# AdaLN attention and MLP layer: prologue reordered (k's and v's weights first, transposes of signs and gate arithmetic placed later)

## Chip, core and metric

The kernel runs on one core of a Trainium2 chip. The metric is the device time of one execution in microseconds (us), the median of the runs shown. The engines are PE (TensorE, with PEld for its weight loads), DVE (VectorE), ACT (ScalarE), POOL (GpSimd) and SP (SyncE, which only issues DMAs here).

## What is computed

The reference, cut to what matters. B = 16 sequences of 256 tokens with 128 features, 16 query heads, 4 key/value heads, 64 wide:

```python
mod = (silu(c) @ wmod).reshape(16, 6, 1, 128)
sa, ca, ga, sb, cb, gb = (mod[:, i] for i in range(6))
ga = (2 * (ga >= 0) - 1) * maximum(abs(ga), 0.25)      # gb likewise
h = layernorm(x) * (1 + ca) + sa
q, k, v = h @ Wq, h @ Wkv[:, :256], h @ Wkv[:, 256:]
q, k = q * cos + rotate_half(q) * sin, k * cos + rotate_half(k) * sin
x = x + ga * (softmax(q @ k.T / 8) @ v @ Wo + bo)
h = layernorm(x) * (1 + cb) + sb
bw = mean(abs(w), axis=1, keepdims=True) * sign(w)     # for w1 and w2
x = x + gb * (gelu(h @ bw1.T + b1) @ bw2.T + b2)
```

## The kernel before

All weights and all 16 sequences stay in SBUF. Products that need more than the PE's one-pass float32 format are split into a high and a low part (`w_hi`, `w_lo`, `h_hi`, `h_lo`, `q_hilo`, `probs_hi`, `probs_lo`), so that one product is several matmuls.

The attention runs as a software pipeline over sequences. `attention_steps` emits a **prologue** (step -1: q, k, v and the row maxima of sequence 0, and no attention), then step 0 (attention of sequence 0 beside q, k, v of sequence 1), then steps 1 to 15, most of them in a loop of two, then a tail in which the MLP of all sequences starts. Each engine runs its own queue in program order; semaphores tie them together. Inside a step there are 8 **slots**, and the table `SLOTS` says by hand what stands in each and in which order: `S0`, `S1` are the score matmuls of the slot's pair of heads, `m` are parts of the product with v, `xT`, `qkv`, `kt`, `qt`, `s`, `mT`, `bc`, `yT`, `zT` are "units" that each fill one of four PSUM banks `unit_ps`, and `stats`, `rstd`, `norm` are the next sequence's layernorm. The same table orders PE, ACT, DVE and POOL. Those parts whose data does not exist yet are left out in the prologue and step 0.

What the change and the prediction speak of:

- **DMA order** (SP, lines 398 to 413): c, x of sequence 0, wmod, Wq, Wkv, the cos and sin tables, biases, w1, w2, the other x, Wo. `wq_in` counts both Wq (16) and Wkv (32).
- **Modulation**: DVE makes silu(c); PE transposes it into `o_ps[0]` (L862); ACT copies it to `c_t` (L550); PE multiplies it by wmod (L866); DVE copies the result to `mod` and adds 1 to two of its six parts (L721, L724); ACT uses it to scale the transposed, normalised x into `h_t` (L564), and PE can start q, k, v (L911 to L913) after `h_hi` and `h_lo`.
- **Weight split**: ACT writes `w_hi` in one instruction over all 1536 columns (L548), DVE writes `w_lo` (L716). On ACT, L548 stands ahead of L550.
- **Rotation** of q and k: for each of the six `qkv` units DVE makes two products (L748, L750), POOL adds them into `rot_sum` (L501), ACT rounds the sum to `qk_rot` (L600), POOL subtracts to get the low part (L505). Then PE transposes by `kt` and `qt` units (L926), ACT evicts them: `k_hi`, `k_lo` (L577, L579) and `q_hilo` (L582). PE's scores for row maxima are the `s` units (L937), reduced by DVE (L758); `mT` transposes the maxima (L941) when all of a quarter are there, ACT copies them (L589), and SP carries them to `q_him` by DMA (L425), for which the scores (L972, L974) wait.
- **Signs** (`signs()` on ACT and PE): sign(w1) and sign(w2) by ACT (L610, L611), 8 transposes by PE into `score_ps` (L1008, L1010), two evictions by ACT (L613, L614). They stand behind slot `SIGNS_AT = 4` of the prologue, on ACT behind `select` (L606) and behind a wait for the gates (`mod_steps` of 8).
- **Gates and scale factors** (`gates()`, `alphas()` on DVE, L787 to L806): 14 instructions behind slot 4 of the prologue. Ten of them are on 128x16 tiles, and most wait for the one ahead:

```python
dve.tensor_scalar(gate_sign[:, :], mod[:, k, :], 0.0, 2.0, ALU.is_ge, ALU.mult)
dve.scalar_tensor_tensor(gate_abs[:, :], mod[:, k, :], -1.0, mod[:, k, :], ALU.mult, ALU.max).then_inc(mod_steps, 1)
dve.wait_ge(mod_steps, 4 * n + 1)
dve.tensor_scalar(gate_abs[:, :], gate_abs[:, :], 0.25, None, ALU.max).then_inc(mod_steps, 1)
```

- The first units of a step share banks with earlier ones: `qkv` of (0, 1), in slot 5, takes the bank of `kt0` and waits in the prologue until ACT has read that one (`k_lo`); `qt0` takes the bank of `kt1`.

Of the kernel before, what the change touches and what calls it, by code (L numbers as in the profile page):

```python
# [35 lines left out]
P = 128  # L36
# [92 lines left out]
SIGNS_AT = 4  # L129
# [133 lines left out]
def adaln_layer(nc, x, wq, wkv, wo, bo, w1, b1, w2, b2, c, wmod, cos, sin, out):  # L263
    ctx = ExitStack()
    with ctx:
# [70 lines left out]
        sign1 = probs[0][:, 0, :, :].rearrange("p h (k d) -> p (h k) d", k=2)  # L336
        sign2 = probs[0][:, 1, :, :].rearrange("p h i -> p (h i)")
# [21 lines left out]
        x0_in, x_in, wq_in, wo_in, rope_in = sem("x0_in"), sem("x_in"), sem("wq_in"), sem("wo_in"), sem("rope_in")  # L359
# [183 lines left out]
        def _(act):  # L543
# [95 lines left out]
            def step(st):  # L639
# [466 lines left out]
```

## Time and profile before

| | us |
|---|---|
| runs | 711.74, 713.76, 713.30 |
| median | 713.3 |
| the profiled execution | 712.71, its span 710.9 |
| PE busy | 672.1 (95% of the span) |
| DVE, ACT, POOL busy | 515.1, 551.4, 430.6 |
| mean granted TensorE clock | 0.978 |

The profile is of one execution. Times in it count from the first instruction. "Idle before" in brackets is how long the engine waited before an instruction and what released it. Matmuls are pipelined and their ends are modelled, so busy times of PE overlap a little and are upper bounds. The granted clock is a share of TensorE's full speed: 1.00 is 2.4 GHz, 0.50 is 1.2 GHz.

### The profile page before, as it was taken

How to read it: one execution, taken by the hardware profiler on the slowest of the kernel's cores; microseconds unless marked ns; L12 is line 12 of the kernel's file. 1: busy time of each engine (PE TensorE's matmuls, PEld its weight loads, DVE VectorE, ACT ScalarE, POOL GpSimd, SP SyncE). 2: the span in 40 equal slices, each digit the busy share in tenths (PEclk: the TensorE clock that was granted, in tenths of full speed). 3: DMA queues.
4: the chain of work that ended last, by engine and by line, in shares of the span. 5: the costliest groups of instructions: out<-in, count | busy, mean ns of one | idle time of the engine just before them, and what ended most of it. 6: DMA issues, size and time to landing. Idle time of an engine off the chain costs nothing.

```text
span 710.9 us, 13528 instructions
## 1 busy us (share of the span) xinstructions
PE 672.1 (95%) x3733; PEld 523.1 (74%) x3733; DVE 515.1 (72%) x1195; ACT 551.4 (78%) x1148; POOL 430.6 (61%) x397
## 2 busy tenths in 40 slices
PE   3488999999999999999999999999999999997897
PEld 3366777777878787878777777778777878666786
DVE  5556787887777777777787878777777777657673
ACT  3558887878788788878788878787887878766586
POOL 0447675867767676858576758577676768452110
PEclk9679999999999999999999999999999999998999
DMA  8011111111111111110201111111101111100111
GB/s 239 13 31 31 33 33 32 32 34 31 28 30 22 31 31 32 29 33 16 46 17 31 31 32 31 31 31 31 30 18 32 31 34 32 33 17 9 31 38 45
DMA packets 31580, 24.75 MB, mean 35 GB/s; under 512 B 16688, under 2 KB 26944, under 8 KB 31552
## 3 DMA queue, kind: packets, MB, share of 16 engines
q1 hardware_dynamic: 31552, 24.40, 16.3%
q8 instruction: 14, 0.23, 0.1%
q14 instruction: 14, 0.11, 0.1%
HBM read 4.47 MB, written 2.10 MB: 9 GB/s over the span
## 4 chain that ended last, share of the span: by engine, by line
PE 89%; DVE 3%; ACT 2%; issue 1%; POOL 1%; DMA 1%; SPq 0%; DVEq 0%; POOLq 0%
PE o_ps L999 15%; PE o_ps L989 11%; PE unit_ps L937 9%; PE score_ps L972 8%; PE score_ps L974 8%; PE unit_ps L926 8%; PE unit_ps L953 8%; PE o_ps L1054 4%; PE unit_ps L911 3%; PE unit_ps L912 3%; PE unit_ps L913 3%; PE unit_ps L947 2%; PE unit_ps L941 2%; DVE o_t L763 1%; PE unit_ps L1032 1%
## 5 line engine op out<-in xcount | busy, mean ns | idle before, releaser
L515 POOL TENSOR_TENSOR probs_lo<-probs,probs_hi 128x512 fp32r<-128x512 f32 x160 | 202.4, 1284 | 72.5 <-ACT probs_hi L651 72.5
L758 DVE TENSOR_REDUCE w_all<-unit_ps 128x2 f32<-128x512 f32 x256 | 166.0, 685 | 51.9 <-PE unit_ps L937 50.4
L501 POOL TENSOR_TENSOR rot_sum<-rot_a,rot_b 128x512 f32<-128x512 f32 (+1 forms) x96 | 104.8, 1098 | 106.7 <-DVE rot_b L750 106.5
L648 ACT ACTIVATE probs<-score_ps 128x512 f32<-128x512 f32 x256 | 150.5, 588 | 20.6 <-PE score_ps L974 18.0
L505 POOL TENSOR_TENSOR qk_rot<-rot_sum,qk_rot 128x512 fp32r<-128x512 f32 (+1 forms) x96 | 105.1, 1102 | 36.0 <-ACT qk_rot L600 36.0
L937 PEld LDWEIGHTS unit_ps<-k_hi,q_hilo 128*128 128x128 f32 x512 | 89.1, 192 | 42.8 <-issue 18.5
L937 PE MATMUL unit_ps<-k_hi,q_hilo 128*128 128x256 f32 x512 | 118.3, 319 | 2.1 <-ACT q_hilo L582 1.6
L972 PE MATMUL score_ps<-q_hilo,k_hi 128*128 128x512 f32 x256 | 113.4, 443 | 1.6 <-DMA q_him<-neg_max_t 1.6
L926 PEld LDWEIGHTS unit_ps<-ident_r,qk_rot 128*128 128x128 f32 x640 | 102.0, 194 | 16.9 <-issue 4.6
L926 PE MATMUL unit_ps<-ident_r,qk_rot 128*128 128x128 f32 x640 | 109.7, 263 | 4.5 <-POOL qk_rot L505 4.2
L763 DVE TENSOR_TENSOR o_t<-o_un,unit_ps 64x256 f32<-64x256 f32 x248 | 103.5, 417 | 5.7 <-PE unit_ps L947 1.3
L974 PE MATMUL score_ps<-q_him,k_lo 65*128 65x512 f32 x256 | 102.0, 398 | 0.0
L989 PE MATMUL o_ps<-probs,v_whole 128*65 128x512 f32 x192 | 98.1, 592 | 0.0
L651 ACT ACTIVATE probs_hi<-score_ps 128x512 fp32r<-128x512 f32 x160 | 94.1, 588 | 0.0
L582 ACT ACTIVATE q_hilo<-unit_ps 128x512 fp32r<-128x512 f32 x128 | 76.2, 596 | 8.5 <-PE unit_ps L926 8.3
L657 ACT ACTIVATE o_un<-o_ps 65x512 f32<-65x512 f32 x128 | 74.3, 581 | 1.9 <-PE o_ps L999 1.0
L748 DVE TENSOR_TENSOR rot_a<-unit_ps,cos_sb 128x512 f32<-128x512 f32 (+1 forms) x96 | 57.2, 596 | 24.0 <-PE unit_ps L941 16.8
L972 PEld LDWEIGHTS score_ps<-q_hilo,k_hi 128*128 128x128 f32 x256 | 48.8, 191 | 16.9 <-issue 9.3
L999 PE MATMUL o_ps<-probs_hi,v_hi 128*65 128x512 f32 x160 | 60.3, 395 | 0.0
L999 PE MATMUL o_ps<-probs_hi,v_lo 128*65 128x512 f32 x160 | 59.8, 411 | 0.0
L953 PE MATMUL unit_ps<-o_t,wo_sb 128*128 128x128 f32 x480 | 59.4, 277 | 0.0
L600 ACT ACTIVATE qk_rot<-rot_sum 128x512 fp32r<-128x512 f32 (+1 forms) x96 | 52.3, 561 | 8.5 <-POOL rot_sum L501 8.5
(119 smaller groups left out, 1128.7 us busy)
## 6 DMA issues: line engine op xcount, KB each, us to landing
q_him<-q_hilo SPq DMA_DIRECT2D x64, 256.0 KB
out_x<-w_all SPq DMA_DIRECT2D x16, 128.0 KB, 1.8
xa<-in_L_attn_x SPq DMA_DIRECT2D x3, 640.0 KB, 7.6
q_him<-neg_max_t SPq DMA_DIRECT2D x64, 4.0 KB
w_all<-in_L_attn_Wq SPq DMA_DIRECT2D x1, 512.0 KB, 4.4
w_sb<-in_L_ffn_w SPq DMA_DIRECT2D x2, 256.0 KB, 2.9
wo_sb<-in_L_attn_Wo SPq DMA_DIRECT2D x1, 512.0 KB, 7.8
sums<-o_un SPq DMA_DIRECT2D x32, 8.0 KB, 2.1
```

What stands on the lines that cost most here:

```text
L505: pool.tensor_tensor(low, total, high.bitcast(F32), ALU.subtract).then_inc(rot_ready, 1)
L515: pool.tensor_tensor(probs_lo[s % 2][:, jc, :, :], probs[s % 2][:, jc, :, :], probs_hi[s % 2][:, jc, :, :].bitcast(F32), ALU.subtract).the ...
L648: ins = act.activation(probs[s % 2][:, jc, :, :].rearrange("p h i -> p (h i)"), score_ps[jc][:, :], ACT.Exp, scale=SCALE)
L758: dve.tensor_reduce(neg_max[u[1] // 4][:, first:first + C], ps[:, :].rearrange("p (c j) -> p c j", c=C), AX.X, ALU.max, negate=True).then_ ...
L763: ins = dve.tensor_tensor(o_t[h * DH:h * DH + DH, u[1], :], o_un[0:DH, u[1], h, :], ps[h * DH:h * DH + DH, 0:N], ALU.mult)
L926: ins = pe.matmul(ps[:, part * P:(part + 1) * P], qk_rot[:, ch, first + h, :, :].rearrange("p t d -> p (t d)"), ident_r[:, :], start=True, ...
L937: ins = pe.matmul(ps[:, ch * N:(ch + 1) * N], q_hilo[par][:, h, ch * P:(ch + 1) * P], k_hi2[par][:, g, :], start=True, stop=True)
L953: ins = pe.matmul(ps[:, own], wo_sb[:, s, :], o_t[:, s, own], start=s == 0, stop=s == PAIRS - 1)
L972: pe.matmul(ps[:, :], k_hi2[par][:, g, js], q_hilo[par][:, hs, :].rearrange("p h i -> p (h i)"), start=True, stop=False)
L974: pe.matmul(ps[:, :], k_lo1[par][:, g, js], q_him[s // 2 % 2][:, s % 2 * 2:s % 2 * 2 + 2, :].rearrange("p h i -> p (h i)"), start=False, s ...
L989: ins = pe.matmul(o_ps[i][0:DH + 1, :], v_whole[par][:, jc, g, :], probs[i][:, jc, :, :].rearrange("p h i -> p (h i)"), start=jc == 0, sto ...
L999: ins = pe.matmul(o_ps[i][0:DH + 1, :], v[par][:, jc, g, :], p[i][:, jc, :, :].rearrange("p h i -> p (h i)"), start=part == 0, stop=part == 5)
```

## The change

1. SP loads Wkv ahead of Wq, with a semaphore for each. ACT writes `w_hi` in two instructions, k's and v's 512 columns first, and `c_t` between the two; DVE splits `w_lo` in the same way. PE waits for the second part of `w_lo` at its third `qkv` unit.
2. On ACT, `ident_r` and the two `select` copies move to the front, where ACT waits for Wkv. The 512-column memset of DVE (L718) moves behind `mod`'s additions.
3. ACT takes the signs behind slot 2 of the prologue, without the wait for the gates, into `probs[1]` instead of `probs[0]`. PE transposes them at the end of the prologue, into the banks `o_ps`; ACT evicts them as its first work of step 0. PE waits for these evictions at the first product with v, where it waited at the start of step 0.
4. DVE takes the gates and scale factors behind slot 3 of step 0 instead of behind slot 4 of the prologue.

```diff
-SIGNS_AT = 4
+SIGNS_AT, GATES_AT = 2, 3
...
-        sign1 = probs[0][:, 0, :, :].rearrange("p h (k d) -> p (h k) d", k=2)
-        sign2 = probs[0][:, 1, :, :].rearrange("p h i -> p (h i)")
+        sign1 = probs[1][:, 0, :, :].rearrange("p h (k d) -> p (h k) d", k=2)
+        sign2 = probs[1][:, 1, :, :].rearrange("p h i -> p (h i)")
...
+            sp.dma_start(w_all[:, INNER:WIDE], wkv).then_inc(wkv_in, 16)
             sp.dma_start(w_all[:, 0:INNER], wq).then_inc(wq_in, 16)
-            sp.dma_start(w_all[:, INNER:WIDE], wkv).then_inc(wq_in, 16)
...
-            act.wait_ge(wq_in, 32)
-            act.activation(w_hi[:, :], w_all[:, :], ACT.Copy).then_inc(w_hi_ready, 1)
+            act.wait_ge(ident_ready, 1)
+            act.activation(ident_r[:, :], ident[:, :], ACT.Copy).then_inc(ident_r_ready, 1)
+            for half in range(2):
+                act.activation(select[32 * half:32 * half + 32, :, :],
+                               ident[0:32, 0:PAIRS].unsqueeze(2).broadcast_to([32, PAIRS, DH]), ACT.Copy).then_inc(select_ready, 1)
+            act.wait_ge(wkv_in, 16)
+            act.activation(w_hi[:, INNER:WIDE], w_all[:, INNER:WIDE], ACT.Copy).then_inc(w_hi_ready, 1)
             act.wait_ge(c_t_ps, 1)
             act.activation(c_t[:, :], o_ps[0][:, 0:B], ACT.Copy).then_inc(c_t_ready, 1)
+            act.wait_ge(wq_in, 16)
+            act.activation(w_hi[:, 0:INNER], w_all[:, 0:INNER], ACT.Copy).then_inc(w_hi_ready, 1)
             act.wait_ge(mod_shifts, 1)
-
-            act.wait_ge(ident_ready, 1)
-            act.activation(ident_r[:, :], ident[:, :], ACT.Copy).then_inc(ident_r_ready, 1)
...
             def signs():
...
-                act.wait_ge(mod_steps, 8)
                 act.wait_ge(ffw_in, 32)
                 act.activation(sign1[:, :, :], w1_sb[:, :, :], ACT.Sign).then_inc(signs_ready, 1)
                 act.activation(sign2[:, :], w2_sb[:, :], ACT.Sign).then_inc(signs_ready, 1)
+
+            def signs_transposed():
+
                 act.wait_ge(sign_ps, 1)
-                act.activation(s1t[:, :, :], score_ps[0][:, :].rearrange("p (k f) -> p k f", k=KF), ACT.Copy).then_inc(signs_t_ready, 1)
-                act.activation(s2t[:, :, :], score_ps[1][:, :].rearrange("p (k f) -> p k f", k=KF), ACT.Copy).then_inc(signs_t_ready, 1)
+                act.activation(s1t[:, :, :], o_ps[0][:, :].rearrange("p (k f) -> p k f", k=KF), ACT.Copy).then_inc(signs_t_ready, 1)
+                act.activation(s2t[:, :, :], o_ps[1][:, :].rearrange("p (k f) -> p k f", k=KF), ACT.Copy).then_inc(signs_t_ready, 1)
...
             def step(st):
+                if st.number == 0:
+                    signs_transposed()
...
+                    if st.number == 0 and s == PAIRS - 1:
+                        act.wait_ge(mod_steps, 8)
...
-                    if st.number == -1 and s == SIGNS_AT:
+                    if st.number == 0 and s == GATES_AT:
                         gates()
                         alphas()
...
+                    if st.number == -1 and (ch, n) == QKV_ORDER[2]:
+                        pe.wait_ge(w_lo_ready, 2)
...
                 if part == 0:
+                    if st.number == 0 and s == 1:
+                        pe.wait_ge(signs_t_ready, 2)
...
-                    pe.wait_ge(signs_t_ready, 2)
...
-                    if st.number == -1 and s == SIGNS_AT:
+                    if st.number == -1 and s == PAIRS - 1:
                         signs()
```

PE at the end of the prologue. Before, the last `mT` and `qt` units are followed at once by the first scores:

```order
L941 MATMUL unit_ps<-ident,w_all 128x128 [waits max_ready]
L926 MATMUL unit_ps<-ident_r,qk_rot 128x128 [waits max_t_ready]
L926 MATMUL unit_ps<-ident_r,qk_rot 128x128 x3
L972 MATMUL score_ps<-q_hilo,k_hi 128x512 [waits signs_t_ready,k_lo_ready,wo_in,q_him_in0,select_ready,consts_ready]
L974 MATMUL score_ps<-q_him,k_lo 128x512
```

In the changed kernel (its lines are some 12 further on: L953 is L941 of before, L938 is L926, L984 and L986 are L972 and L974):

```order
L953 MATMUL unit_ps<-ident,w_all 128x128 [waits max_ready]
L938 MATMUL unit_ps<-ident_r,qk_rot 128x128 [waits max_t_ready]
L938 MATMUL unit_ps<-ident_r,qk_rot 128x128 x3
L1022 MATMUL o_ps<-ident,probs 128x128 [waits signs_ready]
L1022 MATMUL o_ps<-ident,probs 128x128 x3
L1024 MATMUL o_ps<-ident,probs 128x128 x4
L984 MATMUL score_ps<-q_hilo,k_hi 128x512 [waits k_lo_ready,wo_in,q_him_in0,select_ready,consts_ready]
L986 MATMUL score_ps<-q_him,k_lo 128x512
```

The 8 transposes of signs came in here. Before, they stood ahead of the `qkv` unit (0, 1).

DVE in slots 3 and 4 of step 0. Before, four reductions of row maxima (heads 12 to 15) are followed by the next layernorm's statistics:

```order
L750 TENSOR_TENSOR rot_b<-unit_ps,sin_sb 128x512
L758 TENSOR_REDUCE w_all<-unit_ps 128x2 [waits unit_full] x4
L682 BN_STATS stats<-xa 128x6 x2
L685 MEMSET pause 128x1 [waits ln_stats]
L687 BN_AGGR mean_var<-stats 128x2 x2
L690 TENSOR_SCALAR var_eps<-mean_var 128x2 [waits ln_aggr]
```

In the changed kernel:

```order
L768 TENSOR_REDUCE w_all<-unit_ps 128x2 [waits unit_full] x2
L797 TENSOR_SCALAR gate_sign<-mod 128x16 [waits bias_in]
L798 SCALAR_TENSOR_TENSOR gate_abs<-mod 128x16
L801 TENSOR_SCALAR gate_abs<-gate_abs 128x16 [waits mod_steps]
L803 SCALAR_TENSOR_TENSOR mod<-gate_sign,gate_abs 128x16 [waits mod_steps]
L807 TENSOR_SCALAR ga_bo<-mod,bo_sb 128x16 [waits mod_steps]
...
L812 TENSOR_REDUCE alpha<-w_sb 128x4 [waits ffw_in]
L813 TENSOR_REDUCE alpha<-w_sb 128x1
L815 TENSOR_SCALAR alpha<-alpha 128x4 [waits alpha_raw]
L816 TENSOR_SCALAR gb_alpha<-mod,alpha 128x16
L768 TENSOR_REDUCE w_all<-unit_ps 128x2 [waits unit_full] x2
```

The 14 instructions of gates and scale factors (the five left out are the same five for the second gate) now stand between the reductions of heads 12, 13 and those of heads 14, 15.

## Rows read from the trace of the kernel before

**Rows 1.** The page, section 4: the chain that ended last, by engine.

```profile
PE 89%; DVE 3%; ACT 2%; issue 1%; POOL 1%; DMA 1%; SPq 0%; DVEq 0%; POOLq 0%
```

**Rows 2.** Stretches of 1 us: stretch, length, engines' busy us, PEclk, DMA share, GB/s.

```profile
20.00:21.00 1.00, 0.00 (x0) 0.00 (x0) 1.00 (x3) 0.28 (x1) 0.86 (x2) 0.77 0.00 0
34.00:35.00 1.00, 0.97 (x8) 0.83 (x7) 1.00 (x2) 0.44 (x1) 0.00 (x0) 0.90 0.00 0
...
47.00:48.00 1.00, 1.00 (x7) 1.00 (x6) 0.50 (x2) 1.00 (x3) 0.00 (x0) 0.57 0.00 0
```

**Rows 3.** Timeline, the start: start us, busy us, instruction, [idle before <-releaser].

```profile
7.06 0.26 PE L862 MATMUL o_ps<-ident,probs 16*128 16x16 f32 x1 [7.06 <-DVE probs L712]
7.40 1.48 ACT L548 ACTIVATE w_hi<-w_all 128x1536 fp32r<-128x1536 f32 x1 [4.72 <-DMA w_all<-in_L_attn_Wkv]
8.79 0.17 ACT L550 ACTIVATE c_t<-o_ps 128x16 f32<-128x16 f32 x1
...
9.00 2.74 PE L866 MATMUL o_ps<-c_t,probs 128*128 128x16 f32 x12 [1.69 <-ACT c_t L550]
...
12.36 0.31 ACT L554 ACTIVATE ident_r<-ident 128x128 fp32r<-128x128 f32 x1 [3.41 <-DVE mod L724]
12.58 0.55 ACT L564 ACTIVATE h_t<-unit_ps,mod 128x256 f32<-128x256 f32 x1
```

**Rows 4.** Timeline, middle of the prologue, ACT and PE.

```profile
24.06 0.63 ACT L600 ACTIVATE qk_rot<-rot_sum 128x512 fp32r<-128x512 f32 x1 [1.47 <-POOL rot_sum L501]
...
25.80 0.59 ACT L579 ACTIVATE k_lo<-unit_ps 64x512 fp32r<-64x512 f32 x1
...
29.50 0.63 ACT L610 ACTIVATE probs<-w_sb 128x512 f32<-128x512 f32 x1
...
32.32 0.78 PE L911 MATMUL unit_ps<-w_hi,h_hi 128*128 128x512 f32 x1
```

**Rows 5.** The chain that ended last, in order of time: start us, us, what.

```profile
30.70 1.12 PE score_ps L1008 x4
31.82 0.85 PE score_ps L1010 x4
...
40.94 1.85 DMA q_him<-neg_max_t
...
42.93 0.77 PE score_ps L972
```

**Rows 6.** Timeline, end of the prologue, PE.

```profile
40.97 1.12 PE L926 MATMUL unit_ps<-ident_r,qk_rot 128*128 128x128 f32 x4 [0.36 <-ACT neg_max_t L589]
```

**Rows 7.** Timeline, DVE: first instruction of the second gate, last scale factor.

```profile
28.53 0.17 DVE L787 TENSOR_SCALAR gate_sign<-mod 128x16 f32<-128x16 f32 x1
...
30.75 0.23 DVE L806 TENSOR_SCALAR gb_alpha<-mod,alpha 128x16 f32<-128x16 f32 x1
```

**Rows 8.** Timeline, slots 3 to 5 of step 0, DVE, PE and POOL.

```profile
61.30 0.69 DVE L758 TENSOR_REDUCE w_all<-unit_ps 128x2 f32<-128x512 f32 x1 [1.25 <-PE unit_ps L937]
62.70 1.29 DVE L758 TENSOR_REDUCE w_all<-unit_ps 128x2 f32<-128x512 f32 x2 [0.71 <-PE unit_ps L937]
...
66.57 0.50 PE L911 MATMUL unit_ps<-w_hi,h_hi 128*128 128x512 f32 x1 [1.15 <-ACT k_lo L579]
...
67.01 1.29 POOL L505 TENSOR_TENSOR qk_rot<-rot_sum,qk_rot 128x512 fp32r<-128x512 f32 x1
```

**Rows 9.** Timeline, step 2, POOL and DVE.

```profile
146.07 2.54 POOL L515 TENSOR_TENSOR probs_lo<-probs,probs_hi 128x512 fp32r<-128x512 f32 x2
...
146.29 1.09 DVE L778 CAST recip_hi<-recip 128x16 fp32r<-128x16 f32 x1
147.42 1.22 DVE L780 TENSOR_TENSOR recip_lo<-recip,recip_hi 128x16 fp32r<-128x16 f32 x1
```

**Rows 10.** Two stretches of step 0, columns as in Rows 2 (PE, PEld, DVE, ACT, POOL).

```profile
64.65:74.09 9.44, 7.26 (x39) 5.18 (x38) 5.52 (x11) 9.29 (x20) 7.53 (x7) 1.00 0.02 3
60.80:68.30 7.50, 6.35 (x35) 4.77 (x34) 3.76 (x9) 7.38 (x15) 7.50 (x8) 1.00 0.17 35
```

More of the change, by code:

```diff
@@ L356, in ff1_half @@
             return unit_ps[(2 * n + k // 2) % 3][:, k % 2 * N:(k % 2 + 1) * N]
-        x0_in, x_in, wq_in, wo_in, rope_in = sem("x0_in"), sem("x_in"), sem("wq_in"), sem("wo_in"), sem("rope_in")
+        x0_in, x_in, wkv_in, wq_in, wo_in, rope_in = (
+            sem("x0_in"), sem("x_in"), sem("wkv_in"), sem("wq_in"), sem("wo_in"), sem("rope_in"))
         c_in, wmod_in, ffw_in, bias_in = sem("c_in"), sem("wmod_in"), sem("ffw_in"), sem("bias_in")
@@ L603, in signs @@
             def signs():
-                for half in range(2):
-                    act.activation(select[32 * half:32 * half + 32, :, :],
-                                   ident[0:32, 0:PAIRS].unsqueeze(2).broadcast_to([32, PAIRS, DH]), ACT.Copy).then_inc(select_ready, 1)
-                act.wait_ge(mod_steps, 8)
                 act.wait_ge(ffw_in, 32)
@@ L713, in _ @@
             normalise_tokens(1, 0)
-            dve.wait_ge(w_hi_ready, 1)
-            dve.tensor_tensor(w_lo[:, :], w_all[:, :], w_hi[:, :].bitcast(F32), ALU.subtract).then_inc(w_lo_ready, 1)
-            dve.wait_ge(w_lo_ready, 1)
-            dve.memset(w_all[:, 2 * FF:WIDE], 0.0).then_inc(neg_max_zero, 1)
+            for n, cols in enumerate((slice(INNER, WIDE), slice(0, INNER))):
+                dve.wait_ge(w_hi_ready, n + 1)
+                dve.tensor_tensor(w_lo[:, cols], w_all[:, cols], w_hi[:, cols].bitcast(F32), ALU.subtract).then_inc(w_lo_ready, 1)
             dve.wait_ge(mod_ps, 1)
@@ L725, in _ @@
             ins.then_inc(mod_shifts, 1)
+            dve.wait_ge(w_lo_ready, 1)
+            dve.memset(w_all[:, 2 * FF:WIDE], 0.0).then_inc(neg_max_zero, 1)
             def unit(st, place, u):
@@ L1007, in signs @@
                 for k in range(KF):
-                    pe.transpose(score_ps[0][:, k * P:(k + 1) * P], sign1[:, k, :], ident[:, :])
+                    pe.transpose(o_ps[0][:, k * P:(k + 1) * P], sign1[:, k, :], ident[:, :])
                 for k in range(KF):
-                    ins = pe.transpose(score_ps[1][:, k * P:(k + 1) * P], sign2[:, k * P:(k + 1) * P], ident[:, :])
+                    ins = pe.transpose(o_ps[1][:, k * P:(k + 1) * P], sign2[:, k * P:(k + 1) * P], ident[:, :])
                 ins.then_inc(sign_ps, 1)
```

## The prediction

> **What bounds the kernel now.** I read the chain that ended last first: PE carries 89% of the span [rows 1], so a stretch without PE work moves the end one for one, and in the steady part nothing else does. The change touches the first 75 us only, so I read the timeline of that part, engine by engine, and the 1-us stretches for the granted clock. The reader is to see four things.
>
> At the start ACT stands in front: the 16 columns that become c_t are ready when L862 ends at 7.32, but ACT is then busy with the 1536-column w_hi until 8.8 [rows 3]. In the middle PE has nothing to do: k_lo of the first kt unit is done at 26.39, which is all that qkv (0, 1) needs for its bank, yet it starts at 32.32, since ACT takes the signs at 29.50 behind k_hi, k_lo, select and the gates, and PE's queue has the eight transposes in front [rows 4, 5]. The clock is at its lower level of 1.2 GHz for much of this: it falls in the 21st microsecond, is up at 34.2 for some 3 us, and rises for good at 47.9, after PE worked from 30.70 and from 42.93 on [rows 2, 5]. In step 0 POOL is busy 7.50 of 7.50 us from 60.80 to 68.30 [rows 10], just where DVE now gets the gates.
>
> **Part 1: Wkv first, c_t and ident_r earlier.** ACT can copy c_t at 7.4 instead of 8.79: k's and v's third of w_hi costs about a third of 1.48, and Wkv, issued one place earlier, lands before the 7.40 that the wait now shows. Then L866 starts 1.4 earlier. ident_r stood between mod and h_t: ACT starts it at 12.36 and h_t at 12.58, another 0.2. Sum **-1.6** [rows 3]. The rest of w_hi and w_lo, and the memset, lie under L866's 2.74 us and the h_t chain; they would show only if they were over a microsecond longer. Select and ident_r cost nothing where they go: ACT waits there 4.72 us for the weights.
>
> **Part 2: signs out of the middle.** ACT takes the two signs (1.2 us by L610) in the 1.47 us that it waits for rot_sum ahead of L600 [rows 4]; hidden, and if that gap closed, at most 1.2 us would come back. qkv (0, 1) then starts when k_lo is done: 26.39 - 1.6 = 24.8, not 32.32. That is **-7.5** with part 1 in it. qt0 needs k_lo of kt1, 1.8 later, so it starts 0.4 later relative to qkv (0, 1); the chain of the rotation behind qkv hides that. From there the chain to the first scores has waits on DVE, POOL, ACT and a DMA of 1.85 us [rows 5], and keeps its length.
>
> **Part 3: transposes at the end of the prologue.** The maxima's DMA would let the scores start at 42.79 - 7.5 = 35.3. PE ends its last qt at 42.09 - 7.5 = 34.6 [rows 6], then does 8 transposes, at the lower clock 0.85 for four [rows 5], to 36.3. The first score matmul ended at 43.70 and now ends 0.43 behind them (a step of 512 columns at 1.2 GHz), at 36.7: **-7.0** at this point. The two evictions (1.2 us) delay ACT's first exponential, but what PE does next (maxima of four heads, the next x) does not wait for it, and ACT had an idle stretch longer than that ahead of its next instruction; if this cover were gone, at most 1.2 us would come back. PE now has no hole before the scores, so the clock may rise a little sooner relative to the work; DVE's four reductions there bound that to 0.5; I take 0.2. Gain so far **7.2**, bounds 6.6 and 7.5.
>
> **Part 4: gates and scale factors in step 0.** In the prologue they took about 3.3 us of DVE with POOL idle, 2.45 of it from the second gate on [rows 7]. In their new place, three numbers matter. First, an instruction of DVE that has two SBUF inputs or is a copy or scalar operation from SBUF to SBUF does not run beside one of POOL: a cast of 16 columns takes 1.09 us and the subtraction behind it 1.22, each just as long as what is left of a POOL instruction of 1.27, while the same forms take 0.17 elsewhere [rows 9]. The reductions from PSUM keep their 0.6 to 0.7. The ten gate instructions are such forms, nearly all waiting for one another. The reduction of head 13 ends at 61.99 [rows 8]. From there each gate instruction waits for one boundary of POOL's row; counted back from its end at 68.30 in steps of 1.25 they are 62.1, 63.3, 64.6, 65.8, 67.1 and 68.3 [rows 8, 10], for the first six. Then POOL stops, since its next work (rstd) waits for DVE's own statistics. Counting from the sixth on, the uncontended time to the last scale factor is 30.98 - 28.70 = 2.3 [rows 7], so DVE is free at 70.6, and heads 14 and 15 are reduced at 71.9, not 63.99 [rows 8].
>
> Second, PE's transpose of the last maxima (L941), at 64.65 before, waits for them, and PE's queue holds scores, qkv and products with v behind it: PE stands from about 64.8 to 72.0. Up to 74.09, where it met DVE, PE had 7.26 us of work at most in this stretch [rows 10]; in steps of 0.23 per 512 columns, 6.7. At 72.0 + 6.7 = 78.7 it is 4.6 late; with 7.26, 5.2. DVE's own chain to that point starts 7.9 late but no longer waits some 3 us for POOL's rstd, which makes it about 4.8 late, so it does not add. From there PE is dense and the delay passes on whole.
>
> Third, the clock. After an idle stretch of 2 us it fell once [rows 2], so after 7 us I take it as fallen; it came back after 3.5 us of work (30.70 to 34.2) and after 4.9 (42.93 to 47.9) [rows 2, 5]. Each costs half: 1.7 to 2.5, and I take **1.9**, some of it lying beside waits. Cost **6.5**, bounds 4.6 and 7.7.
>
> On which of the ten instructions wait: scalar_tensor_tensor appears in no row beside a busy POOL. If its four were free, six instructions would still wait and the end would be 0.5 earlier. The Trainium skill (GPSIMD Engine Reference, section 8, Key points) says that GpSimd shares its SBUF interfaces with VectorE and contends with instructions in a 2-port mode or with two SBUF inputs, which takes in this form; by the page the cost stands at 6.5, by the measured forms alone at 6.0.
>
> **Sum**: -7.2 + 6.5 = -0.7 on the profiled execution's 712.7. On the median, 713.3, that gives **712.6**. The runs shown spread over 2.0 us, and a measurement can tell some 0.3%, 2.1 us, from no change.
>
> **Rivals.**
> - *DVE does not pay for POOL.* The gates cost 3.3 us; heads 14 and 15 are reduced at 66.6. PE waits 2 us instead of the 1.15 that it waits now for k_lo, and the 0.8 goes into the later wait for a DMA: cost 0 to 0.8, so about **706.8**. For it: only 16 columns per instruction. Against: rows 9, where 16 columns wait a whole POOL instruction, again and again. Chance 0.2.
> - *Half of the cost comes*: POOL's row in step 0 is shorter or shifted in the new timing, or PE keeps its clock. Cost 4, time **710**. Chance 0.08.
> - *The clock stays down.* It was low from 20.5 to 34.2, 13.7 us, since PE's work came in pieces [rows 2]. In step 0, PE behind the 7-us hole is fed by DVE and ACT that are late too. Then the clock costs 6.8 instead of 1.9, and the time is **717.5**. It decides from about 10 us of low clock on. Against it: the scores, the qkv unit and the products with v wait ready, so PE should be dense. The Trainium skill (TensorE: Matmul & The Clock Gate, Part 1) calls the ramp less than 1% of a typical kernel's span; 1% here would be 7.1, an estimate with which the sum would be 717.8. Chance 0.1.
>
> **How the numbers follow.** Forecast 0.62, own range 710.6 to 714.6 (gain and cost at their bounds, not all at once). A sixth of that lies below 711.2: 0.10. Faster by over 0.3%: 0.20 + 0.08 + 0.10 = 0.38. Slower by over 0.3% (above 715.4): 0.10. Within: 0.52. The range 706.0 to 714.8 takes in the first two rivals and leaves out the third.
>
> **What would show it.** L866's successor starting at about 7.6; qkv (0, 1) near 24.8; the first scores near 36.5; no gap on ACT ahead of the signs. In step 0, some 7 us earlier than here: gate instructions of about 1.2 us each, five or six of them; POOL idle for some 3 us ahead of rstd; PE idle for about 7 us ahead of the last maxima's transpose, and a granted clock of 0.5 for 3 to 5 us behind it. Gate instructions of 0.17 us would prove the first rival; a clock low for 10 us the third. If the first scores start later than 38, my part 2 or 3 is wrong.

## The result and the profile after

The changed kernel takes **710.68 us** (median of 11 runs, 709.22 to 712.00); the kernel before, run beside it on the same chip, 712.35 (11 runs, 710.74 to 714.13). The ratio is 0.9974 with a 95% interval of 0.9961 to 0.9986: 1.9 us faster, by the interval 1.0 to 2.8. That is 0.26%, within the 0.3% that the prediction called no difference, though the interval reaches 0.39%, and inside its range; its own narrower range, 710.6 to 714.6, holds the time by less than 0.1 us. The point forecast was 1.9 us too high, of which 0.9 lies in the three runs it was set on (713.3 against 712.35 here). The profiled execution took 710.61 us with a span of 708.8, against 712.71 and 710.9 before. Both sides of the sum came, the gain larger and the cost smaller than forecast: at the reduction of head 13 in step 0 the kernel is 8.2 us ahead, at 71.6 it is 2.5 us ahead, and at the end of the span 2.1.

The page of the changed kernel, section 4, the chain that ended last by engine. PE still carries nine tenths of the chain [rows 1], and DVE's share of it has grown from 3% to 5%:

```profile
PE 90%; DVE 5%; ACT 2%; POOL 1%; issue 1%; DVEq 0%; POOLq 0%
```

The timeline of the changed kernel (start us, busy us, instruction, idle before and releaser), the places of the prologue that answer to [rows 3 to 6]. L556 is the copy of `c_t`, L876 the product with wmod, L611 and L612 the signs, L923 the first product of q, k, v, L938 the transposes of `kt` and `qt`, L1022 and L1024 those of the signs, L984 the scores:

```profile
6.16 0.63 ACT L554 ACTIVATE w_hi<-w_all 128x512 fp32r<-128x512 f32 x1 [2.15 <-DMA w_all<-in_L_attn_Wkv]
...
7.35 0.18 ACT L556 ACTIVATE c_t<-o_ps 128x16 f32<-128x16 f32 x1 [0.56 <-PE o_ps L872]
...
7.58 2.74 PE L876 MATMUL o_ps<-c_t,probs 128*128 128x16 f32 x12 [0.27 <-ACT c_t L556]
...
20.87 0.61 ACT L611 ACTIVATE probs<-w_sb 128x512 f32<-128x512 f32 x1
...
22.43 0.63 ACT L605 ACTIVATE qk_rot<-rot_sum 128x512 fp32r<-128x512 f32 x1 [0.43 <-POOL rot_sum L502]
...
24.82 0.80 PE L923 MATMUL unit_ps<-w_hi,h_hi 128*128 128x512 f32 x1 [1.76 <-ACT k_lo L584]
...
33.47 0.66 PE L938 MATMUL unit_ps<-ident_r,qk_rot 128*128 128x128 f32 x4 [0.36 <-ACT neg_max_t L594]
...
34.44 0.60 PE L1024 MATMUL o_ps<-ident,probs 128*128 128x128 f32 x4
35.44 0.47 PE L984 MATMUL score_ps<-q_hilo,k_hi 128*128 128x512 f32 x1 [0.40 <-DMA q_him<-neg_max_t]
```

ACT now waits for PE, not PE for ACT, ahead of `c_t`; the product with wmod is 1.42 us earlier. The signs fit into ACT's wait for `rot_sum`, of which 0.43 is left of 1.47. The `qkv` unit (0, 1) starts at 24.82, 7.5 earlier. The eight transposes take about 1.1 us, and the scores still wait 0.40 for the DMA of the maxima: they are 7.49 us earlier than before.

The granted clock of the changed kernel, in stretches (stretch, length, busy us of PE, PEld, DVE, ACT, POOL, PEclk, DMA share, GB/s):

```profile
32.00:33.00 1.00, 1.00 (x4) 0.37 (x2) 0.58 (x2) 0.00 (x0) 0.00 (x0) 0.51 0.70 139
...
60.00:61.00 1.00, 0.00 (x0) 0.00 (x0) 0.90 (x5) 0.18 (x1) 0.09 (x1) 0.64 0.00 0
61.00:67.00 6.00, 3.32 (x9) 2.47 (x10) 4.61 (x16) 1.83 (x4) 0.70 (x1) 0.50 0.02 2
```

It rises at 33.0 and stays up to 60.3, where before it rose at 34.2, fell again, and rose for good only at 47.9 [rows 2]. At 60.3 it falls once more, in PE's new hole, and it is back at 67.1.

The timeline of the changed kernel in slots 3 and 4 of step 0, DVE, POOL and PE, the place that answers to [rows 8]. L768 reduces the maxima, L797 to L816 are the gates and scale factors, L516 and L506 POOL's row, L953 the transpose of the last maxima, L949 the products where PE meets DVE again:

```profile
52.61 2.56 POOL L516 TENSOR_TENSOR probs_lo<-probs,probs_hi 128x512 fp32r<-128x512 f32 x2
...
53.13 0.69 DVE L768 TENSOR_REDUCE w_all<-unit_ps 128x2 f32<-128x512 f32 x1 [1.27 <-PE unit_ps L949]
...
53.73 0.20 DVE L797 TENSOR_SCALAR gate_sign<-mod 128x16 f32<-128x16 f32 x1
...
53.86 0.16 DVE L798 SCALAR_TENSOR_TENSOR gate_abs<-mod 128x16 f32<-128x16 f32 x1
...
54.05 1.16 DVE L801 TENSOR_SCALAR gate_abs<-gate_abs 128x16 f32<-128x16 f32 x1
...
55.25 1.22 DVE L803 SCALAR_TENSOR_TENSOR mod<-gate_sign,gate_abs 128x16 f32<-128x16 f32 x1
...
58.82 1.31 DVE L798 SCALAR_TENSOR_TENSOR gate_abs<-mod 128x16 f32<-128x16 f32 x1
58.84 1.25 POOL L506 TENSOR_TENSOR qk_rot<-rot_sum,qk_rot 128x512 fp32r<-128x512 f32 x1
...
60.16 0.17 DVE L801 TENSOR_SCALAR gate_abs<-gate_abs 128x16 f32<-128x16 f32 x1
...
62.25 1.28 DVE L768 TENSOR_REDUCE w_all<-unit_ps 128x2 f32<-128x512 f32 x2
...
63.68 0.45 PE L953 MATMUL unit_ps<-ident,w_all 128*128 128x128 f32 x1 [7.04 <-DVE w_all L768]
...
64.49 0.70 POOL L489 TENSOR_TENSOR rstd<-var_eps,minus_half 128x2 f32<-128x2 f32 x1 [4.40 <-DVE var_eps L698]
...
71.63 0.40 PE L949 MATMUL unit_ps<-k_hi,q_hilo 128*128 128x256 f32 x2
```

The last reduction before the gates starts at 53.13, against 61.30: 8.17 us ahead. Five gate instructions take 1.16 to 1.31 us (the two left out of the fence are 1.19 and 1.30). L801 starts at 54.05 and ends at 55.21, with POOL's pair; the second L798 ends at 60.13, with POOL's L506 at 60.09; from 60.16 on, with POOL idle, the same forms take 0.17. Heads 14 and 15 are reduced from 62.25 to 63.53, and PE stands 7.04 us. The same product where PE meets DVE stands in the kernel before at:

```profile
74.09 0.50 PE L937 MATMUL unit_ps<-k_hi,q_hilo 128*128 128x256 f32 x2 [0.19 <-DVE w_all L758]
```

### The profile page after: what moved, and what is told of

It reads as the page before. It is cut to its first block, busy times and chain, and to the rows that moved or that the text cites. A ratio compares the mean times of both kernels' runs of the same rounds, so it can differ in the third digit from the quotient of the medians.

```text
span 708.8 us, 13529 instructions
## 1 busy us (share of the span) xinstructions
PE 673.6 (95%) x3733; PEld 523.7 (74%) x3733; DVE 519.5 (73%) x1196; ACT 551.8 (78%) x1149; POOL 430.2 (61%) x397
## 4 chain that ended last, share of the span: by engine, by line
PE 90%; DVE 5%; ACT 2%; POOL 1%; issue 1%; DVEq 0%; POOLq 0%
PE o_ps L1013 15%; PE o_ps L1003 11%; PE unit_ps L949 9%; PE score_ps L984 9%; PE unit_ps L938 8%; PE score_ps L986 8%; PE unit_ps L965 8%; PE o_ps L1068 4%; PE unit_ps L923 3%; PE unit_ps L924 3%; PE unit_ps L925 3%; PE unit_ps L959 2%; PE unit_ps L953 2%; DVE o_t L773 1%; DVE w_all L768 1%
## 5 line engine op out<-in xcount | busy, mean ns | idle before, releaser
L516 POOL TENSOR_TENSOR probs_lo<-probs,probs_hi 128x512 fp32r<-128x512 f32 x160 | 202.1, 1283 | 71.9 <-ACT probs_hi L657 71.8
L768 DVE TENSOR_REDUCE w_all<-unit_ps 128x2 f32<-128x512 f32 x256 | 166.4, 686 | 51.7 <-PE unit_ps L949 50.2
L506 POOL TENSOR_TENSOR qk_rot<-rot_sum,qk_rot 128x512 fp32r<-128x512 f32 (+1 forms) x96 | 105.1, 1102 | 36.6 <-ACT qk_rot L605 36.6
L949 PEld LDWEIGHTS unit_ps<-k_hi,q_hilo 128*128 128x128 f32 x512 | 88.8, 191 | 40.6 <-issue 17.6
L949 PE MATMUL unit_ps<-k_hi,q_hilo 128*128 128x256 f32 x512 | 118.1, 318 | 0.4 <-ACT q_hilo L587 0.4
L938 PEld LDWEIGHTS unit_ps<-ident_r,qk_rot 128*128 128x128 f32 x640 | 102.0, 194 | 17.9 <-issue 4.4
L938 PE MATMUL unit_ps<-ident_r,qk_rot 128*128 128x128 f32 x640 | 110.3, 264 | 4.7 <-POOL qk_rot L506 4.0
L984 PE MATMUL score_ps<-q_hilo,k_hi 128*128 128x512 f32 x256 | 113.0, 441 | 0.4 <-DMA q_him<-neg_max_t 0.4
L986 PE MATMUL score_ps<-q_him,k_lo 65*128 65x512 f32 x256 | 101.6, 397 | 0.0
L984 PEld LDWEIGHTS score_ps<-q_hilo,k_hi 128*128 128x128 f32 x256 | 48.8, 191 | 15.7 <-issue 9.1
```

The source lines that it names most:

```text
L506: pool.tensor_tensor(low, total, high.bitcast(F32), ALU.subtract).then_inc(rot_ready, 1)
L516: pool.tensor_tensor(probs_lo[s % 2][:, jc, :, :], probs[s % 2][:, jc, :, :], probs_hi[s % 2][:, jc, :, :].bitcast(F32), ALU.subtract).the ...
L768: dve.tensor_reduce(neg_max[u[1] // 4][:, first:first + C], ps[:, :].rearrange("p (c j) -> p c j", c=C), AX.X, ALU.max, negate=True).then_ ...
L938: ins = pe.matmul(ps[:, part * P:(part + 1) * P], qk_rot[:, ch, first + h, :, :].rearrange("p t d -> p (t d)"), ident_r[:, :], start=True, ...
L949: ins = pe.matmul(ps[:, ch * N:(ch + 1) * N], q_hilo[par][:, h, ch * P:(ch + 1) * P], k_hi2[par][:, g, :], start=True, stop=True)
L984: pe.matmul(ps[:, :], k_hi2[par][:, g, js], q_hilo[par][:, hs, :].rearrange("p h i -> p (h i)"), start=True, stop=False)
```

## The experiments

The theory: the change gains about 7 us in the prologue, of which part 1 is 1.6; and it pays most of it back because dependent DVE instructions each wait for the end of a POOL instruction in slot 3 of step 0, PE stands behind them, and the clock falls. The rivals: DVE does not pay for POOL, and the gain itself is small; or the clock is the main cost. A ratio is always to the kernel before, run on the same chip.

### Part 4 alone

The kernel before, with only the gates and scale factors moved; ACT waits for them at the end of step 0 instead of in the prologue.

```diff
-SIGNS_AT = 4
+SIGNS_AT, GATES_AT = 4, 3
...
-                    if st.number == -1 and s == SIGNS_AT:
+                    if st.number == 0 and s == GATES_AT:
                         gates()
                         alphas()
```

> Part 4 alone on the kernel before: gates and scale factors behind slot 3 of step 0, nothing else moved. Theory (each gate instruction waits for the end of a POOL instruction, PE stands some 7 us ahead of the last maxima's transpose, then works at 1.2 GHz for some us): slower than before by 5.7 us (4.6 to 6.5), gate instructions of about 1.2 us. Rival (only the 3.3 us of DVE work count, most of them under other waits): slower by 0 to 1 us.

Measured: 718.37 us (5 runs) beside 712.66, ratio 1.0077 (1.0064 to 1.0090): **5.7 us slower**, 4.6 to 6.4. The timeline of this kernel, DVE and PE in step 0:

```profile
62.79 1.16 DVE L792 TENSOR_SCALAR gate_abs<-gate_abs 128x16 f32<-128x16 f32 x1
...
67.69 1.18 DVE L792 TENSOR_SCALAR gate_abs<-gate_abs 128x16 f32<-128x16 f32 x1
...
72.21 0.45 PE L942 MATMUL unit_ps<-ident,w_all 128*128 128x128 f32 x1 [6.84 <-DVE w_all L759]
```

Five waits again (the three left out take 1.22, 1.19 and 1.24) and the same hole, without anything of the prologue. The place of the gates alone makes the kernel slower, and the rival that DVE doesn't pay is out.

### All but part 4

The changed kernel with gates and scale factors back behind slot 4 of the prologue.

```diff
-                    if st.number == 0 and s == GATES_AT:
+                    if st.number == -1 and s == 4:
                         gates()
                         alphas()
```

> The changed kernel with part 4 undone: gates and scale factors back behind slot 4 of the prologue, ACT not waiting for them. Theory: no hole of PE in step 0; in exchange DVE's 3.3 us now lie ahead of the rotation of qkv (0, 1), which starts about 2.7 us later; 8.2 - 2.7 = 5.5 us faster than before, 706.8. Rival (the expected gain was lost elsewhere, not in the gates): no faster than the changed kernel, 710.7 or more.

Measured: 708.90 us (5 runs), ratio 0.9943 (0.9930 to 0.9956): 4.1 us faster than before by the ratio, 1.4 us less than the 5.5 that was expected. The timeline of this kernel, DVE in the prologue:

```profile
26.08 0.17 DVE L797 TENSOR_SCALAR gate_sign<-mod 128x16 f32<-128x16 f32 x1
...
29.58 0.69 DVE L758 TENSOR_TENSOR rot_a<-unit_ps,cos_sb 128x512 f32<-128x512 f32 x1 [0.21 <-PE unit_ps L949]
```

With `qkv` (0, 1) ready by 26.5, the gates now stand ahead of its rotation, which starts at 29.58 instead of 26.51. The scores start at 39.05 instead of 35.44, and 3.9 earlier than before, which is about the gain measured. So the old place is no longer free once `qkv` (0, 1) comes early; but slot 3 of step 0 is dearer still, by 2.2 us.

### Gates and scale factors where DVE waits anyway

Both in the prologue, the gates behind the first `h_lo`, the scale factors behind the statistics.

```diff
                     dve.tensor_tensor(h_lo[0][:, :], h_t[:, :], h_hi[0][:, :].bitcast(F32), ALU.subtract).then_inc(h_lo_ready, 1)
+                    if st.number == -1:
+                        gates()
...
                             statistics(st.count(1, 1, 2), 0 if st.number == B - 2 else st.batch(2))
+                            if st.number == -1:
+                                alphas()
...
-                    if st.number == 0 and s == GATES_AT:
-                        gates()
-                        alphas()
```

> Gates behind the first h_lo of the prologue, where DVE waits 2.5 us for PE and ACT and POOL is idle; scale factors behind the statistics, where DVE waits for POOL's rstd. Theory: both are hidden, the whole gain of parts 1 to 3 is left: 8.2 us faster than before, 704.2 (703.5 to 705.5), gate instructions of 0.17 us. Rival (the gain of 8 us at the middle of step 0 is given back later anyway, by waits further on): 706 to 709.

Measured: **704.40 us** (4 runs, 704.18 to 706.19), ratio 0.9891 (0.9875 to 0.9907), 7.8 us faster than before. The timeline of this kernel, DVE's first gate instruction and last scale factor, and the longest wait of PE from 36 to 66:

```profile
12.48 0.17 DVE L799 TENSOR_SCALAR gate_sign<-mod 128x16 f32<-128x16 f32 x1
...
22.41 1.31 DVE L818 TENSOR_SCALAR gb_alpha<-mod,alpha 128x16 f32<-128x16 f32 x1
...
58.17 0.50 PE L924 MATMUL unit_ps<-w_hi,h_hi 128*128 128x512 f32 x1 [1.19 <-ACT k_lo L584]
```

Ten gate instructions take 1.8 us in all (12.48 to 14.25), while POOL is idle and DVE waits for `v_hi`. The one that meets POOL, at 22.41, waits 1.31 us, and nobody waits for it. The hole is gone. Against the kernel with the gates in their old place (0.9943) this one is 3.7 us faster. Part 4 costs the changed kernel about 6 us (ratios 0.9974 and 0.9891: 0.0083 of 712.5 is 5.9), as it cost the kernel before 5.7.

### Work for PE in the hole: behind the wait, and ahead of it

To price the clock by itself, PE gets transposes of the identity, which nothing reads, into a free score bank. First 56 of them in the unit of the last maxima, behind its wait for a unit bank:

```diff
                 if kind == "mT":
+                    if st.number == 0 and u[1] == 3:
+                        pe.wait_ge(probs_ready, 9)
+                        for n in range(56):
+                            pe.transpose(score_ps[0][:, n % 4 * P:(n % 4 + 1) * P], ident[:, :], ident[:, :])
                     pe.wait_ge(max_ready, st.count(16, 4 * (u[1] + 1), ahead(u)))
```

> The changed kernel with 56 transposes of the identity (about 6 us of PE work) in PE's hole, ahead of the last maxima's transpose in step 0; nothing reads them. Theory: the granted clock stays at 1.00 through the hole, and the 3.4 us at 0.50 behind it go: 1.5 to 1.7 us faster than the changed kernel, about 709.1. Rival (the lower clock lay beside waits on DVE and cost nothing): the same as the changed kernel, 710.7.

Measured: 715.76 us (6 runs), ratio 1.0045 (1.0030 to 1.0061): 5 us slower than the changed kernel, not faster. The timeline of this kernel, PE:

```profile
62.70 8.28 PE L955 MATMUL score_ps<-ident 128*128 128x128 f32 x56 [6.14 <-DVE w_all L768]
70.82 0.27 PE L957 MATMUL unit_ps<-ident,w_all 128*128 128x128 f32 x1
```

The experiment missed its aim. The unit waits first for its bank, whose reader is the late reduction itself, so the transposes ran behind the hole. It still measured something: PE's work from there on is 7.1 us later and runs at full clock from the start, and the kernel 5.1 us slower. Work put on PE here passes to the end, as the prediction assumed, and the 2.0 between the two is what the higher clock gave back. Then 70 of them ahead of that wait, from 56.5 on:

```diff
                         if w[0] == "part":
+                            if st.number == 0 and w[1] == ("mT", 3):
+                                pe.wait_ge(probs_ready, 9)
+                                for n in range(70):
+                                    pe.transpose(score_ps[0][:, n % 4 * P:(n % 4 + 1) * P], ident[:, :], ident[:, :])
                             unit(st, PLACE[w[1]], *w[1:])
```

> As e4, but the transposes (70, about 6 us at full clock) stand ahead of PE's wait for the bank, so that they fill the hole itself. Theory: the granted clock stays at 1.00 from 35 us on, and the 3.4 us of work at 0.50 take 1.7: about 1.5 us faster than the changed kernel, 709.1. Rival (the low clock lies beside waits on DVE): 710.7.

Measured: 709.34 us (6 runs) beside 712.72, ratio 0.9953 (0.9941 to 0.9965), 1.5 us less than the changed kernel by the ratios. The timeline of this kernel, PE, and its stretches:

```profile
56.47 7.80 PE L1082 MATMUL score_ps<-ident 128*128 128x128 f32 x70
64.11 0.27 PE L953 MATMUL unit_ps<-ident,w_all 128*128 128x128 f32 x1
...
70.47 0.48 PE L949 MATMUL unit_ps<-k_hi,q_hilo 128*128 128x256 f32 x2
```

```profile
60.00:64.00 4.00, 4.00 (x39) 4.00 (x37) 3.86 (x13) 0.20 (x1) 0.14 (x1) 1.00 0.00 0
64.00:68.00 4.00, 4.00 (x24) 3.23 (x23) 2.74 (x11) 3.20 (x8) 1.47 (x2) 1.00 0.02 3
```

The hole is filled, the clock stays at its upper level, and the work behind it, though it starts 0.43 later (64.11 for 63.68), is done sooner: from the transpose of the last maxima to the place where PE meets DVE again it takes 6.36 us (64.11 to 70.47), and 7.95 in the changed kernel (63.68 to 71.63). This prices the clock at 1.6 us; by the ratios it is 1.5 plus that 0.43, 1.9, though the intervals of the two ratios overlap a little. Of the 6 us that part 4 costs, then, not quite two belong to the clock and about four to the standing itself.

### One number: slot 0 instead of slot 3

```diff
-SIGNS_AT, GATES_AT = 2, 3
+SIGNS_AT, GATES_AT = 2, 0
```

> The changed kernel with gates and scale factors behind slot 0 of step 0, where DVE waits 1.9 us for PE and POOL is idle for 3.9 us. Theory: gate instructions of 0.17 us, the next reduction about 1.4 us later, no hole: 704.5 to 706. Rival (3.3 us more of DVE's work in step 0 cost the same wherever they stand): 710.7.

Measured: 704.45 us (4 runs, 703.99 to 705.61), ratio 0.9887 (0.9871 to 0.9903). The timeline of this kernel, DVE, first gate instruction and the reduction behind the last scale factor, and POOL:

```profile
39.27 0.17 DVE L797 TENSOR_SCALAR gate_sign<-mod 128x16 f32<-128x16 f32 x1
...
41.29 1.28 POOL L516 TENSOR_TENSOR probs_lo<-probs,probs_hi 128x512 fp32r<-128x512 f32 x1 [3.96 <-ACT probs_hi L657]
...
42.65 0.68 DVE L768 TENSOR_REDUCE w_all<-unit_ps 128x2 f32<-128x512 f32 x1
```

The 14 instructions take 3.4 us here, not 8.5: the forms that took 1.16 to 1.31 in slot 3 take 0.17 to 0.23, since POOL is idle up to 41.29. Only the last but one meets POOL, at 42.26, and takes 0.33 instead of 0.17. PE waits for DVE 0.25 us at most from 36 to 66. The same code in the same step is as good as in the prologue. What costs is slot 3, not step 0.

### Gates early, scale factors in slot 3

```diff
                     dve.tensor_tensor(h_lo[0][:, :], h_t[:, :], h_hi[0][:, :].bitcast(F32), ALU.subtract).then_inc(h_lo_ready, 1)
+                    if st.number == -1:
+                        gates()
...
                     if st.number == 0 and s == GATES_AT:
-                        gates()
                         alphas()
```

> The ten gate instructions early in the prologue as in e3, the four of the scale factors behind slot 3 of step 0 as in the changed kernel. Theory: the two reductions (1.2 us) and two waits for POOL put heads 14 and 15 about 3 us later, PE stands for some 1.3 us ahead of the last maxima's transpose, which takes the place of its 1.2 us wait for k_lo: 704.4 to 705.5. Rival (what costs is that DVE's order is broken at this place, not the ten waits): 707 or more.

Measured: 704.92 us (4 runs), ratio 0.9889 (0.9874 to 0.9905). The timeline of this kernel, DVE in slot 3, and PE's transpose of the last maxima:

```profile
53.73 0.68 DVE L814 TENSOR_REDUCE alpha<-w_sb 128x4 f32<-128x512 f32 x1
...
55.12 1.34 DVE L818 TENSOR_SCALAR gb_alpha<-mod,alpha 128x16 f32<-128x16 f32 x1
```

```profile
57.79 0.30 PE L954 MATMUL unit_ps<-ident,w_all 128*128 128x128 f32 x1 [1.18 <-DVE w_all L770]
```

Two reductions of 512 columns from SBUF (0.68 each) don't wait beside the busy POOL, one operation on 16 columns does. DVE spends 2.6 us here, PE waits 1.18, and the time is the same as without: a single wait is hidden, since those 1.18 us take the place of the 1.19 that PE waits for `k_lo` in the kernel with all of part 4 early. It is the chain of the gates, each waiting in turn, that PE can't cover.

### Part 1 alone

The kernel before with Wkv first, the two halves of `w_hi` and `w_lo`, `ident_r` ahead and `c_t` between; signs, transposes and gates stay.

```diff
...
-            act.wait_ge(wq_in, 32)
-            act.activation(w_hi[:, :], w_all[:, :], ACT.Copy).then_inc(w_hi_ready, 1)
...
+            act.wait_ge(wkv_in, 16)
+            act.activation(w_hi[:, INNER:WIDE], w_all[:, INNER:WIDE], ACT.Copy).then_inc(w_hi_ready, 1)
             act.wait_ge(c_t_ps, 1)
             act.activation(c_t[:, :], o_ps[0][:, 0:B], ACT.Copy).then_inc(c_t_ready, 1)
+            act.wait_ge(wq_in, 16)
+            act.activation(w_hi[:, 0:INNER], w_all[:, 0:INNER], ACT.Copy).then_inc(w_hi_ready, 1)
...
```

> Part 1 alone on the kernel before: Wkv first, w_hi and w_lo in two pieces with c_t between, ident_r ahead. Theory: q, k, v start 1.6 us earlier, and the chain through POOL to the gates and signs passes it on: 1.6 us faster than before (1.2 to 1.8). Rival (the weights' landing or the x load decides later): 0 to 0.5 us faster.

Measured: 711.20 us (9 runs) beside 712.72, ratio 0.9974 (0.9963 to 0.9986), 1.9 us by the ratio and 1.5 by the medians. The timeline of this kernel has the first scores 1.61 earlier than [rows 5], the same as the first `qkv`:

```profile
41.32 0.77 PE L978 MATMUL score_ps<-q_hilo,k_hi 128*128 128x512 f32 x1 [0.84 <-DMA q_him<-neg_max_t]
```

Part 1 alone is as fast as the whole change: parts 2 to 4 together were worth nothing that can be told. Parts 2 and 3 were not run by themselves; how the rest of the gain divides between them is read from the traces.

### A warm clock in the prologue

The kernel with gates early again, twice: once as it was, once with 36 and 12 transposes of the identity, which nothing reads, in two stretches in which PE waits, ahead of the first `kt` and of `qkv` (0, 1).

```diff
                         if w[0] == "part":
+                            idle = {("kt", 0): 36, ("qkv", 0, 1): 12}.get(w[1], 0) if st.number == -1 and w[2] == 0 else 0
+                            for n in range(idle):
+                                pe.transpose(score_ps[0][:, n % 4 * P:(n % 4 + 1) * P], ident[:, :], ident[:, :])
                             unit(st, PLACE[w[1]], *w[1:])
```

> e3 with transposes of the identity in PE's two idle stretches of the prologue, 36 ahead of the first kt unit and 12 ahead of qkv (0, 1); nothing reads them. Theory: the granted clock, which e3 has at 0.50 from 21 to 34 us, stays at 1.00, and the links of the chain that PE carries there (two qkv units, the maxima's products, together some 3 us at 0.50) halve: 1 to 2 us faster than e3, 702.4 to 703.4. Rival (the chain there belongs to ACT and POOL, and the fillers are in its way): 704.4 or more.

> e3 again, on the same chip as e9, so that the two can be set side by side. Both theories: 704.4, as in its first runs.

Measured: 705.00 us with the transposes (4 runs, 704.35 to 705.43, ratio 0.9888, 0.9871 to 0.9904), 705.78 without (4 runs, 704.55 to 706.17, ratio 0.9892, 0.9876 to 0.9909), beside 713.25 of the kernel before, all on another chip than the first runs of the kernel with gates early. No gain can be told. The stretches of the kernel with transposes:

```profile
25.00:30.00 5.00, 3.06 (x19) 2.33 (x19) 3.09 (x6) 3.43 (x7) 2.34 (x3) 0.96 0.02 5
30.00:35.00 5.00, 4.58 (x17) 3.76 (x18) 2.58 (x4) 0.67 (x2) 1.85 (x2) 0.50 0.26 53
```

And its timeline, PE:

```profile
24.89 0.50 PE L924 MATMUL unit_ps<-w_hi,h_hi 128*128 128x512 f32 x1 [1.29 <-ACT k_lo L584]
...
35.60 0.78 PE L985 MATMUL score_ps<-q_hilo,k_hi 128*128 128x512 f32 x1
```

The clock is up to 29.6, and PE's pieces are half as long up to there, but each starts when ACT lets it, after waits of 1.29, 0.89 and 0.82 us: `qkv` (0, 1) at 24.89 as in the changed kernel, the scores at 35.60. PE, its pieces now short, was busy 3.06 us from 25 to 30, and at 29.6 the clock fell; it was back at 36.5. So the low stretch was moved and not removed: the first trace of the kernel without the transposes has it from 22.0 to 32.2 (not from 21 to 34, as the expectation says). Shown is that up to 29.6 the prologue's chain belongs to ACT, POOL and DVE; what a clock that stays up through all of it would bring was not measured.

The two traces of the kernel without the transposes differ where the clock rises. Its stretches in the first run (span 702.3):

```profile
30.00:35.00 5.00, 4.57 (x23) 3.50 (x22) 3.36 (x6) 1.23 (x3) 2.13 (x2) 0.78 0.26 53
35.00:40.00 5.00, 3.89 (x22) 2.94 (x23) 2.99 (x5) 4.45 (x10) 1.67 (x2) 1.00 0.27 56
```

and in the second (span 704.0):

```profile
30.00:35.00 5.00, 4.64 (x18) 3.65 (x18) 3.32 (x6) 1.21 (x3) 1.85 (x2) 0.50 0.26 53
35.00:40.00 5.00, 4.71 (x23) 3.85 (x21) 2.31 (x4) 3.63 (x8) 1.92 (x2) 0.72 0.26 52
```

The same program, 1.7 us apart, and the clock up at 32.2 in the first and at 37.8 in the second (a mean of 0.78 over 5 us is 2.2 us at 0.50, one of 0.72 is 2.8). In the first the scores start at 35.37 and head 13 is reduced at 52.89; the timeline of the second trace, PE and DVE:

```profile
36.03 0.78 PE L985 MATMUL score_ps<-q_hilo,k_hi 128*128 128x512 f32 x1
...
54.06 0.69 DVE L770 TENSOR_REDUCE w_all<-unit_ps 128x2 f32<-128x512 f32 x1 [1.25 <-PE unit_ps L950]
```

Of the 1.7 us, 1.2 are there by the reduction of head 13. The two traces are of two chips, so whether the chip has a part in it is not shown. The 1.7 us are the size of the scatter between runs of every kernel here; that the clock is the cause of all of it was not tested.

## Why the prediction was right, and where its terms were off

**Part 1, -1.6**: right. The product with wmod began at 7.58 (forecast about 7.6), the first `qkv` 1.62 earlier (12.62 for 14.24), and the part alone gives 1.5 to 1.9 us. The weights landed early enough: ACT could start on k's and v's at 6.16.

**Part 2, `qkv` (0, 1) at 24.8**: right, 24.82. The signs lie in ACT's wait, and the gap did not close: 0.43 of it is left.

**Part 3, -7.0 at the scores and 0.2 from the clock**: the term for the clock was mis-sized. The step has the eight transposes at the lower clock, 0.85 for four, and lets them end at 36.3. In the profiled execution the clock rose at 33.0; they took half, the DMA of the maxima became the last to end, and the scores came 7.5 us earlier. After that the kernel before ran at the lower clock up to 47.9 [rows 2] and the changed one at the upper, which DVE's reductions let through in part: another 0.7, so 8.2 at 53.13 instead of 7.2. The bound of 7.5 was too tight, since I took DVE's reductions to set the pace there, whatever the clock. But the clock does not rise there in every execution: in the second trace of the kernel with the gates early it rose at 37.8, four of the transposes took 0.87, and head 13 was reduced at 54.06, 7.24 us ahead of the kernel before, as forecast; in its first trace, at 52.89, it was 8.4 ahead. What the step left out is that the rise has two places, 1.2 us apart in gain, of which 7.2 is the lower. In time the kernel with the gates early measures the gain at 7.8 us by the ratio and 8.3 by the medians, and in its second set of runs at 7.7 and 7.5.

**Part 4, cost 6.5 (4.6 to 7.7)**: the mechanism was right, the size 0.8 too large. The waits on POOL ended where they were forecast. There were five and not six, since the first two instructions fell on one boundary of POOL's row, the middle of its pair of products at about 53.9 (53.73 and 53.86, 0.20 and 0.16 us), and neither waited. But the last wait ended at 60.13, which in the frame of the kernel before (8.17 later) is the forecast 68.3; heads 14 and 15 were reduced at 63.53 + 8.17 = 71.7 (forecast 71.9), and PE went on at 71.85 (forecast 72.0). The term that was too large is PE's work from there to the place where it meets DVE: 6.7, against 6.36 measured at full clock. With 0.15 for the start and 0.3 for the clock, that makes the 0.8. The open question of scalar_tensor_tensor is settled: two of its four took 1.22 and 1.31 us, each to the end of a POOL instruction. The Trainium skill (GPSIMD Engine Reference, section 8, Key points) counts every VectorE instruction with two SBUF inputs among those that contend, and this trace agrees for that form. PE stood 7.04 us (forecast about 7), POOL 4.40 ahead of `rstd` (about 3).

**The clock, cost 1.9 (1.7 to 2.5)**: right in kind, and at its lower bound in size. It was low from 60.3 to 67.1; PE's work from 63.68 on, 3.4 us of it, took twice its time, which is 1.7, and the kernel with the hole filled gives 1.6 by its trace and 1.9 by the ratio. The rival that the clock stays down for 10 us (717.5) did not come: scores, `qkv` and products with v did wait ready, and PE was dense. The Trainium skill (TensorE: Matmul & The Clock Gate, Part 1) calls the ramp less than 1% of a typical kernel's span; the one behind this hole was 0.2%, which agrees, and the 717.8 that the prediction estimated from a full 1% did not come.

**The sum.** Forecast -7.2 + 6.5 = -0.7. In the trace -8.2 + 5.7 = -2.5 at 71.63, where PE meets DVE again (74.09 in the kernel before), -2.1 at the end of the span, and -1.9 by the ratio. Both terms were off in the same direction, 1.0 and 0.8, so they did not cancel; 0.4 was lost again between 71.63 and the end, where and why is open. At which of its two places the clock rises was outside the forecast: had it risen late here too, the time would have lain about 1 us nearer to it, an estimate from the 7.24 above. **The rivals**: that DVE does not pay for POOL (706.8) is refuted by the kernel with part 4 alone. "Half of the cost" gave 710, nearer to the measured 710.68 than the forecast of 712.6, but its mechanism did not come: the cost was 5.7 and not 4, POOL's row was neither shorter nor shifted, and the clock fell. The time alone could not have told the two apart. "No measurable difference", at 0.52, was the case that came, by 0.04%, though the interval leaves a gain of 1.0 to 2.8 us as real.

## What to carry to other kernels

Small DVE operations from SBUF belong where POOL is idle, whatever their size: of the forms measured here (tensor_scalar, scalar_tensor_tensor, cast, tensor_tensor with both inputs in SBUF) an operation on 16 columns took up to 1.34 us beside a busy POOL instead of 0.17 to 0.23, and a chain of them pays this again and again. Before moving work to a "free" slot, read POOL's row there, and who stands behind DVE; here the number 0 in place of 3 would have brought 6 us more, and the first part alone as much as all four. When a change moves one part of a prologue forward, price the others anew: the old place of the gates, where nobody waited for them before, cost 3.7 us afterwards (708.90 against 704.40, by the ratios).

## What the runs showed that was not expected

- Filler work for PE kept the clock up through a hole of 7 us (70 transposes of 128 columns, 7.80 us, granted clock 1.00) and brought 1.5 us; in the prologue the same trick brought nothing: up to 29.6 the waits on ACT took over what PE saved, and then the clock fell after all.
- A filler stands behind every wait that comes before it in PE's queue: put behind the bank's wait, the first attempt cost 5 us instead of bringing 1.5.
- The clock rose at 32.2 us in one execution and at 37.8 in another of the same program, on another chip, with 1.7 us of span between them.
- Two reductions with one SBUF input of 512 columns took 0.68 us beside a busy POOL (53.73 to 55.00, its pair of products from 52.63 to 55.18), while tensor_scalar on 16 columns took 1.34.
